# First expert layer of a two-layer decoder: float32 products on slots in expert order, replaced by three split passes, one listing of all slots and a collection by token

## The diff under test

Each weight is split once per expert by GpSimd into a rounded part and the rest (`split`), both fp32r, in rings of three experts; whole weights land in a ring of two, and a fetch waits for the split two experts before. Every float32 product with weights becomes three fp32r passes (high by high, high by low, low by high). The transposed rows and hidden rows are split by ScalarE and VectorE on their way out of PSUM. One listing of all 47 blocks is made ahead, from each token's four slots; GpSimd gathers the rows into a region that holds all blocks, 12 ahead of its fourth split and 8 ahead of each of the next, and the remaining splits follow the last gather. Results are stored by slot in DRAM, and after the last block each token's four rows are gathered (32 gathers) and added with their weights on VectorE. Lines that are removed are those of the kernel above; of the diff most of the added ones are shown. Left out are declarations, waits that only take a new name, and the counting of experts, which moves.

```diff
...
-W0RING, XGRING = 4, 4
+IN0 = 2 * KC * H0
+WCOLS0 = IN0 + (H0T + 1) * C
+W0RING = 3
 W0DMAS = 6
+GATHERS = 8
+SAFE0 = TOKENS // SLOTS
+PICKS = TOP0 * TILES
+ROUNDER = 12582912.0
...
-        pair, j, ring = e // 2, e % 2, e % W0RING
+        pair, j, ring = e // 2, e % 2, e % 2
         weights_in = self.weights_in[ring]
+        if e >= 2:
+            sp.wait_ge(self.ready, e - 1)
...
+        down = self.sources[2][pair]
+        sp.dma_start(self.whole[:, ring, IN0:IN0 + H0T * C], down[:, H0T * C * j:H0T * C * (j + 1)]).then_inc(weights_in, 16)
...
+    def split(self, pool, e):
+        ring, whole = e % W0RING, self.whole[:, e % 2, :]
+        pool.wait_ge(self.weights_in[e % 2], 16 * W0DMAS * (e // 2 + 1))
+        pool.tensor_tensor(self.high[:, ring, :], whole, self.k.one[:].broadcast_to([P, WCOLS0]), ALU.mult)\
+            .then_inc(self.rounded, 1)
+        pool.wait_ge(self.rounded, e + 1)
+        pool.tensor_tensor(self.low[:, ring, :], whole, self.high[:, ring, :].bitcast(F32), ALU.subtract)\
+            .then_inc(self.ready, 1)
...
+        pool.memset(self.whole[:, :, IN0 + H0T * C:], 0.0).then_inc(self.tail_set, 1)
...
-        pool.iota(self.lane_back[:], [[0, 1]], base=0, channel_multiplier=-1,
+        pool.iota(self.names[:], [[0, TOP0], [P, TILES]], base=0, channel_multiplier=1,
...
+        pool.memset(self.steps[:, 0:1], -1.0).then_inc(const_set, 1)
+        for e in range(2):
+            self.split(pool, e)
...
     def write_rows(self, sp, norm):
...
+        self.fetch(sp, W0RING)
         sp.wait_ge(norm.normed, TILES)
-        sp.dma_start(self.rows[0:TOKENS, 0:C].rearrange("(t p) c -> p t c", p=P), k.xn[:]).then_inc(self.rows_out, 16)
...
+        sp.dma_start(self.rows.rearrange("(t p) c -> p t c", p=P), self.k.xn[:]).then_inc(self.rows_out, 16)
+        sp.wait_ge(self.rows_out, 16)
...
+        xgt = [tmp(f"xgt{s}", [P, 2, KC, SLOTS], F32R) for s in range(2)]
+        ht = [tmp(f"ht{s}", [P, 2, H0T + 1, SLOTS], F32R) for s in range(2)]
...
+        pair_at = lambda j: PICKS * (SLOTS + j * BLOCKS0)
+        block_hit, table = [halves[:, pair_at(j):pair_at(j + 1)].rearrange("p (n b) -> p n b", b=BLOCKS0) for j in range(2)]
+        xg = region[:, 0:BLOCKS0 * C].rearrange("p (b c) -> p b c", c=C)
+        yg = region[:, 0:PICKS * C].rearrange("p (n c) -> p n c", c=C)
+        by_slot = nc.dram_tensor("e0_by_slot", (BLOCKS0 * SLOTS, C), F32, kind="Internal").ap()
...
+                pool.wait_ge(tables.rows_out, 16)
+                pool.wait_ge(ids_set, 1)
+                pool.wait_ge(experts_set, 1)
+                first, of = 0, W0RING
+                for upto in (*range(SAFE0 * 3 // 2, BLOCKS0, SAFE0), BLOCKS0):
+                    for b in range(first, upto):
+                        if b >= GATHERS:
+                            pool.wait_ge(xg_in[b % GATHERS], 16 * (b // GATHERS))
+                        pool.indirect_dma_start(out=xg[:, b, :], out_offset=None, in_=tables.rows[:, :],
+                                                in_offset=bass.IndirectOffsetOnAxis(ap=ids[:, b:b + 1], axis=0))\
+                            .then_inc(xg_in[b % GATHERS], 16)
+                    first = upto
+                    for e in range(of, of + 1 if upto < BLOCKS0 else E0):
+                        freed = pool.value_load(last_block[0:1, e - W0RING:e - W0RING + 1], min_val=1, max_val=BLOCKS0)
+                        pool.wait_ge(down_done, freed)
+                        tables.split(pool, e)
+                    of += 1
+
+                for j in range(4):
+                    pool.wait_ge(y_out[j], 16 * len(range(j, BLOCKS0, 4)))
+                pool.wait_ge(slots_set, 1)
+                pool.wait_ge(turned, BLOCKS0)
+                for t in range(TILES):
+                    for c in range(TOP0):
+                        n = TOP0 * t + c
+                        if n >= GATHERS:
+                            pool.wait_ge(yg_in[n % GATHERS], 16 * (n // GATHERS))
+                        pool.indirect_dma_start(out=yg[:, n, :], out_offset=None, in_=by_slot[:, :],
+                                                in_offset=bass.IndirectOffsetOnAxis(
+                                                    ap=slots[:, TILES * c + t:TILES * c + t + 1], axis=0))\
+                            .then_inc(yg_in[n % GATHERS], 16)
...
+                pe.wait_ge(tabled, 1)
+                for n in range(PICKS):
+                    if n % (PICKS // 2) == 0:
+                        pe.wait_ge(lanes_hit, n // (PICKS // 2) + 1)
+                    last = pe.matmul(k.ps[:, 4, 0:BLOCKS0], lane_hit[:, n, :], table[:, n, :], start=n == 0,
+                                     stop=n == PICKS - 1)
+                last.then_inc(listed, 1)
+
+                def turn(b):
+                    pe.wait_ge(xg_in[b % GATHERS], 16 * (b // GATHERS + 1))
...
+                    for n, (a, z) in enumerate(PASSES):
+                        if (c, a) == (0, 1):
+                            pe.wait_ge(xt_low, b + 1)
+                        for m in range(2):
+                            at = (KC * m + c) * H0
+                            w = (high, low)[z][:, bass.ds(expert_of[b] % W0RING, 1), at:at + H0]
+                            last = pe.matmul(k.ps[:, 2 * (b % 2) + m, 0:H0], xgt[a][:, b % 2, c, :],
+                                             w.rearrange("p a n -> p (a n)"), start=c == 0 and n == 0,
+                                             stop=c == KC - 1 and n == 2, skip_group_check=True)
...
+                    pe.wait_ge(ht_high, b + 1)
+                    if b >= 2:
+                        pe.wait_ge(y_ready, b - 1)
+                    for n, (a, z) in enumerate(PASSES):
+                        if a == 1:
+                            pe.wait_ge(ht_low, b + 1)
+                        for q in range(H0T + 1):
+                            rows, at = P if q < H0T else H0R, IN0 + q * C
+                            w = (high, low)[z][0:rows, bass.ds(expert_of[b] % W0RING, 1), at:at + C]
+                            last = pe.matmul(k.ps[:, 4 + 3 * (b % 2), 0:C], ht[a][0:rows, b % 2, q, :],
+                                             w.rearrange("p a n -> p (a n)"), start=n == 0 and q == 0,
+                                             stop=n == 2 and q == H0T, skip_group_check=True)
...
+                pe.wait_ge(ids_set, 1)
                 pe.wait_ge(experts_set, 1)
-                for i in range(-3, BLOCKS0 + 1):
+                pe.wait_ge(tail_zeroed, 1)
+                for i in range(-1, BLOCKS0 + 1):
                     if 0 <= i < BLOCKS0:
                         inward(i, 0)
                     if i >= 1:
                         turn_h(i - 1)
                     if 0 <= i < BLOCKS0:
                         inward(i, 1)
...
-                    if 0 <= i + 1 < BLOCKS0:
+                    if i + 1 < BLOCKS0:
                         turn(i + 1)
                         expert_of.append(pe.value_load(expert[0:1, i + 1:i + 2], min_val=0, max_val=E0 - 1))
                     if i >= 1:
...
-                def out_xt(b):
+                def high_xt(b):
                     act.wait_ge(turned, b + 1)
-                    act.activation(xgt[:, b % 2, :, :].rearrange("p c s -> p (c s)"), k.ps[:, 6, 0:KC * SLOTS], ACT.Copy)\
-                       .then_inc(xt_out, 1)
+                    if b >= 2:
+                        act.wait_ge(up_product, b - 1)
+                    act.activation(xgt[0][:, b % 2, :, :].rearrange("p c s -> p (c s)"), k.ps[:, 6, 0:KC * SLOTS], ACT.Copy)\
+                       .then_inc(xt_high, 1)
...
+                def high_ht(b):
                     act.wait_ge(h_turned, b + 1)
...
+                        act.wait_ge(down_done, b - 1)
+                    act.activation(ht[0][:, b % 2, :, :].rearrange("p q s -> p (q s)"), k.ps[:, 5, :], ACT.Copy)\
+                       .then_inc(ht_high, 1)
...
+                def store(b):
+                    act.wait_ge(y_ready, b + 1)
+                    act.dma_start(by_slot[b * SLOTS:(b + 1) * SLOTS, :], y[:, b % 4, :]).then_inc(y_out[b % 4], 16)
...
+                shift_add = lambda to, of, n: dve.tensor_tensor(to[:, :, 8:SPAN], of[:, :, 8:SPAN],
+                                                                of[:, :, 8 - n:SPAN - n], ALU.add)
+                link(shift_add(tally[0], chosen_pad, 1))
+                link(shift_add(tally[1], tally[0], 2))
+                link(shift_add(tally[0], tally[1], 4))
+                link(shift_add(tally[1], tally[0], 8))
+                for c in range(TOP0):
+                    last = dve.scalar_tensor_tensor(out=nth[:, c, :, :], in0=tally[1][:, :, 8:SPAN], scalar=float(c + 1),
+                                                    in1=chosen, op0=ALU.is_equal, op1=ALU.mult)
...
+                of_picks = lambda a: a[:].rearrange("p (o t) e -> p o t e", o=1).broadcast_to([P, TOP0, TILES, E0])
```

(145 more changed lines are left out.)

206 lines of the change are left out of this document (48 added, 158 removed).

## The computation

```python
logits = xf @ gate_inp.T
topv, topi = jax.lax.top_k(logits, K)                      # K = 4 of E = 16
w = jax.nn.softmax(topv.astype(jnp.float32), axis=-1)
dense_w = jnp.zeros((n, E), x.dtype).at[jnp.arange(n)[:, None], topi].set(w)
u = jnp.einsum('nc,ehc->neh', xf, W_up)                    # C = 256, H = 448
g = jnp.einsum('nc,ehc->neh', xf, W_gate)
h = jax.nn.silu(g) * u
y = jnp.einsum('neh,ech,ne->nc', h, W_down, dense_w)
```

## Baseline

| | |
|---|---|
| median of 3 runs | 1173.17 us (1172.34 to 1174.97) |
| the profiled execution | 1172.03 us, its span 1170.3 us |
| TensorE busy (PE) | 929.5 us, 79% of the span |
| weight loads (PEld) | 646.5 us, 55% |
| VectorE (DVE) | 696.6 us, 60% |
| ScalarE (ACT) | 449.4 us, 38% |
| GpSimd (POOL) | 334.6 us, 29% |
| mean granted TensorE clock | 0.815 of full speed |

### One profiled run, no edit

The page is one execution under the profiler, slowest core; times in us unless marked ns, Lnnn a source line. Parts: engine busy times, 40 slices in busy tenths (PEclk is TensorE's granted clock), DMA queues, the critical chain, the costliest instruction groups (busy, mean ns, idle before and its releaser), DMA issues. The chain is left out here.

```text
span 1170.3 us, 19404 instructions
## 1 busy us (share of the span) xinstructions
PE 929.5 (79%) x6474; PEld 646.5 (55%) x6487; DVE 696.6 (60%) x1595; ACT 449.4 (38%) x1270; POOL 334.6 (29%) x489
## 2 busy tenths in 40 slices
PE   8897534999999999366878989979968512599997
PEld 4696412656656655245656766767847401355554
DVE  3477776434444342162385585584583398788887
ACT  2342221333333333115876556556420022254453
POOL 0100002444434444244324104114000171244442
PEclk9999656999999999768566669678656755799999
DMA  4000630565554422200102102102001110143341
GB/s 136 5 1 1 189 127 22 142 154 136 129 133 98 94 47 40 65 26 1 38 1 45 31 1 47 30 1 54 22 9 30 33 67 0 68 130 125 123 133 49
DMA packets 85254, 75.58 MB, mean 65 GB/s; under 512 B 49302, under 2 KB 74134, under 8 KB 84918
## 3 DMA queue, kind: packets, MB, share of 16 engines
q1 hardware_dynamic: 76150, 61.82, 18.0%
q0 software_dynamic: 9024, 12.71, 6.3%
HBM read 59.56 MB, written 14.95 MB: 64 GB/s over the span
## 5 line engine op out<-in xcount | busy, mean ns | idle before, releaser
L896 PE MATMUL ps<-e_w,e_xgt 128*128 x376 | 163.7, 559 | 1.4 <-ACT e_xgt L946 1.4
L1553 ACT ACTIVATE a_e<-ps,a_nmax 128x128 f32<-128x128 f32 (+1 forms) x256 | 104.4, 422 | 105.0 <-DVE a_nmax L1628 104.8
L264 PE MATMUL ps<-ident,xn 128*128 128x128 f32 x96 | 23.1, 404 | 119.4 <-DVE xn L246 113.6
L1628 DVE TENSOR_REDUCE a_nmax<-ps 128x2 f32<-128x256 f32 (+1 forms) x128 | 65.3, 553 | 80.6 <-PE ps L1385 80.2
L1399 PE MATMUL ps<-ident,a_e 128*128 128x128 f32 x384 | 83.0, 377 | 28.1 <-ACT a_et L1567 19.1
L917 PE MATMUL ps<-e_w,e_ht 128*128 (+1 forms) x376 | 98.4, 392 | 0.8 <-ACT e_ht L956 0.8
L1860 POOL TENSOR_TENSOR e_wb<-e_staged,one 128x768 bf16<-128x768 f32 x48 | 72.1, 1503 | 88.5 <-PE ps L1953 88.5
L1049 DVE COPY e_id_back<-ps 128x2 f32<-128x2 f32 x47 | 7.5, 160 | 150.4 <-PE ps L875 150.4
L845 POOL DMA_INDIRECT e_total<-e_y,e_ids x47 | 74.5, 1586 | 69.9 <-ACT e_y L964 56.8
L896 PEld LDWEIGHTS ps<-e_w,e_xgt 128*128 128x128 f32 x376 | 64.9, 192 | 53.6 <-issue 53.6
L837 POOL DMA_INDIRECT e_xg<-e_rows,e_ids x47 | 47.9, 1020 | 157.5 <-DVE e_ids L1052 126.9
(11 more groups left out here) (266 smaller groups left out, 1898.4 us busy)
## 6 DMA issues: line engine op xcount, KB each, us to landing
e_staged<-in_e_w SPq DMA_DIRECT2D x48, 384.0 KB, 3.0
e_w<-in_e_gate SPq DMA_DIRECT2D x16, 384.0 KB, 3.4
e_w<-in_e_up SPq DMA_DIRECT2D x16, 384.0 KB, 5.0
e_w<-in_e_down SPq DMA_DIRECT2D x16, 384.0 KB, 5.1
a_de<-a_dg SPq DMA_DIRECT2D x16, 128.0 KB, 3.3
a_blk<-a_de SPq DMA_DIRECT2D x4, 512.0 KB, 3.5
a_dy<-a_inv SPq DMA_DIRECT2D x4, 512.0 KB, 2.6
a_xtri<-a_dy SPq DMA_DIRECT2D x16, 128.0 KB, 3.7
```

The costliest lines, as they stand in the source:

```text
L896: last = pe.matmul(k.ps[:, 2 * (b % 2) + m, 0:H0], xgt[:, b % 2, c, :], w[:, bass.ds(expert_of[b] % W0RING, 1), at:at + H0].rearrange("p a ...
L1553: last = act.activation(e[:, at % 2, i, cols], bank[:, cols], ACT.Exp, bias=nmax[:, kind, head + i, t:t + 1], accum_out=den[:, kind, b % 2 ...
L1628: dve.tensor_reduce(nmax[:, kind, head:head + 2, t], pair[:, :, cols], AX.X, ALU.max, negate=True)\
```

## Expected

The prediction took TensorE to set the pace in the first expert layer, busy 282 of 284 us. Its terms, -53 + 20 + 13 + 25 = +5 us, gave 1178 us, with a range of 1152 to 1202 us.

## Measured

Change in run time: +7.4%.

The changed kernel takes 1262.6 us (median of 4 runs, 1261.83 to 1262.95) against 1174.07 us before (1172.34 to 1180.49): a ratio of 1.0742, with a 95% interval of 1.0701 to 1.0784. It is slower by 88.5 us. The span of the profiled execution grew from 1170.3 to 1261.1 us, by 90.8.

| stretch | before, us | after, us | difference |
|---|---|---|---|
| cross attention, from its first vector operation to the next norm | 29.8 | 49.9 | +20.0 |
| that norm and the router, up to the expert layer | 16.6 | 23.6 | +7.1 |
| routing and listing, up to the first product with weights | 20.2 | 26.7 | +6.6 |
| the 47 blocks, to the end of the last product | 286.8 | 300.2 | +13.3 |
| the tail, to the next layer's norm | 15.7 | 54.0 | +38.3 |

The account below looks back on a forecast made before the run.

Parts of the forecast that it names:

- -53 on TensorE: First expert layer: a block falls from 6.0 to about 4.9 us, so 47 blocks save some 53 us.
- +20 for waits on the splits: Up to expert 8, GpSimd needs 117 us plus waits, TensorE wants that expert after about 100: stalls about 20 us.
- +13 in the head: Ahead of the blocks: cross attention some 4 us later, normalisation some 5 more, listing about 4 more: 13 us.
- +25 in the tail: Last product to next norm: 15.5 us becomes about 40 with a store and 32 gathers of 1.02 us: 25 more.
- the price of the down products of 256 columns: Expert blocks, way down: a split pass costs 0.13 us at 256 columns, so twelve take 1.6 us or less.
- its eight records on the way down, taken as 1.7 us: Expert block of the kernel before: the eight float32 records of 256 columns take about 1.7 us.
- The forecast for the inward products: Expert blocks, inward: a split pass of 448 columns costs 0.20 us, so twelve take 2.4 us or less.
- an overlap without a size: Expert blocks: the twelve inward and twelve down passes take 2.4 and 1.6 us, or less where they overlap.
- 9 of them by splits beside the cross attention and the norm: Head: two splits end the cross attention some 4 us later; the third, beside the normalisation, adds some 5 more.
- The row that the forecast used: Normalisation in the head: eight vector operations took 8.41 us beside GpSimd passes, priced as some 5 us more.
- The single listing: Head, ahead of the blocks: the one listing's wide comparisons add about 4 us.
- The forecast of about 40 us for the whole tail: Last product to the next norm: a store and 32 gathers of 1.02 us follow, about 40 us.

## Looking back

### Why the forecast had the right side and a far too small size

The forecast was 1178 us, 5 us slower, as a sum of -53 on TensorE, +20 for waits on the splits, +13 in the head (all ahead of the blocks) and +25 in the tail (all behind them). Measured were 88.5 us more (1262.6 against 1174.1).

The main cause is that the three split passes hardly made TensorE faster (a block went from 6.0 to 5.69 us, some 15 us over 47 blocks where 53 were forecast), while everything they brought along cost time. The hidden size of 448 leaves 64 rows for the last of four products on the way down, and between products on 128 rows each such product is dear: four products of 256 columns take 0.86 us. With that product on 128 rows, the upper 64 zero, four take 0.47 us, and the changed kernel falls from 1262.6 to 1216.0 us: 46.6 of the 88.5 us. The other 42 stayed. Where nothing else held TensorE, the 47 blocks fell from 271.3 to 216.6 us by this alone. That is a loss of 55 us, about the size of the gain that was forecast. Before, one product in each block had 64 rows; the three passes make it three. The largest of the costs beside it are the collection at the end, 38 us more, the first three splits beside VectorE, 27 us, and the later splits, 29 us of the blocks.

Point by point:

- **The block was forecast to fall from 6.0 to about 4.9 us; it fell to 5.69.** The step that failed is the price of the down products of 256 columns, taken as 0.13 us from the first attention, where every product has 128 rows. Here they take 0.21. The kernel before already showed it: its eight records on the way down, taken as 1.7 us, took 2.0 (348.07 to 350.08), as the three distances at the two on 64 rows were about 0.31 us in place of 0.22. Neither the address of the weights, which comes from a register (with constants a block stayed at 5.69 us), nor the length of the load (189 ns in the fast form as well) is the reason. What the timelines show is that the loads of the product on 64 rows and of the one behind it start together with their products, where a load between products on 128 rows starts 0.11 us ahead. The forecast for the inward products, 0.20 us at 448 columns, held. The forecast's own terms add up to 5.05 us for a block; the rest, down to 4.9, was an overlap without a size. With 128 rows throughout, the block took 4.51 us, better than forecast, at 0.12 us for each of the twelve. The Trainium skill, in "TensorEngine Tiling (Array Packing)", section "Key Properties", says that changing the tiling mode drains TensorE; the trace agrees, with 0.20 us into the product on 64 rows and 0.32 us from it to the next one, in place of 0.12. That a product on 64 rows is such a change of mode is not shown by more than these distances.

- **TensorE was forecast to wait about 20 us for the splits; the waits came as forecast, but a lower clock came with them.** The trace shows 19.7 us of waits, and a granted clock of 0.86 over the first 113 us of blocks, where TensorE idled in between. With the fetches and splits of experts 3 to 15 left out the clock was 1.00 from 12 us behind the first product on, and the blocks took 29 us less, the kernel 24.6 us less (1238.0). The forecast had no term for the 9 us between 19.7 and 29. They fit the clock: behind the wait that ended at 299.61 us TensorE worked 5.3 us at 0.50 and got through 16 products and transposes, where a later window shows 45 in 8.4 us at 1.00. No run separated the clock from the waits. GpSimd makes eight gathers at 1.25 us between two splits of 11 us, 21 us for each expert, where TensorE was through with one after about 14 us (resumed at 299.61 us, waiting again from 313.5). The last wait for a split ended at 341.66 us, while the last gathers were running; behind them it never waited for one again. That the waits came to the forecast's 20 us is luck: gathers were slower than forecast (1.25 us from start to start, not 1.02) and so was TensorE (5.69 us for a block, not 4.9), and with all rows used, at 4.51 us for a block, the waits were 35.5 us. Another order of gathers and splits wasn't tried.

- **The head was forecast to grow by 13 us, 9 of them by splits beside the cross attention and the norm; these two grew by 27.** The forecast priced a slowdown of long operations and the end of GpSimd's work. In fact VectorE's shortest operations stood still: on eight numbers in each partition, 0.17 us alone, they took up to 5.97 us, each to the end of the GpSimd pass beside it, and they hang on one another. Six such operations stood 27.5 us above 0.17 each. The row that the forecast used, 8.41 us for eight operations, held the same: six took 0.41 us, and two, 2.89 and 3.65 us, ended with GpSimd's two passes. Taken as 5 us more for the whole row, it hid that an operation caught by a pass can wait for its end, however short it is. The norm's statistics beside the same passes kept their 2.71 and 0.62 us. With the first three splits on ScalarE (their low part zero, the third fetch left out) both stretches were back at 29.6 and 16.5 us, and the kernel took 1236.8 us. The Trainium skill, in "SBUF — State Buffer", section "Who interferes with whom", says that a vector operation with two inputs in SBUF, or one in a two-port mode, contends with a pass of GpSimd that reads SBUF, and that the later one blocks fully; the trace agrees, down to the ends that coincide within 0.03 us. The single listing was forecast at about 4 us more and cost 6.6.

- **The tail was forecast to grow by 25 us; it grew by 38.** The kind was right, and the size of two terms was off. Gathers in a row start 1.25 us apart, not 1.02 (the mean busy time of one in the kernel before), which is 7 us more over 32. The forecast of about 40 us for the whole tail left some 7 us for all the rest, which took 14: 3 to the first gather, 2 from the last one to the end of the additions, and 9 for the switch of stages. That switch isn't new, but it took about 5 us before, from the landing of the rows read back (5.1 us behind 485.19) to the norm at 495.13; why it takes 9 now is open. With half of the gathers the tail fell from 54.0 to 32.7 us (one run).

What is left open: 5.5 us of the 90.8 lie in stretches with an unchanged program, ahead of the cross attention and in the second layer. The runs differ by as much there, and no cause was sought. The single effects don't add up to the whole, as a faster TensorE waits longer for the splits. No run combined the repairs, so it isn't shown whether three passes can beat the float32 products in this layer.

### What to carry to other kernels

Take the price of a product from rows of the same shape, rows and columns both: before splitting a contraction into more passes, look for pieces that don't fill 128 rows, and try them filled with zeros, since for the 64 rows here that alone was worth 47 us. Put no long GpSimd pass beside a chain of short VectorE operations on SBUF before a trace has shown which of them wait: here operations of 0.17 us waited up to 5.97 us for the pass beside them, while the norm's statistics did not. And price a helper engine by its cadence, not by its sum: eight gathers and a split came to 21 us here, against the time that one expert's blocks take.

### What the runs showed of the hardware that was not expected

A product on 64 rows among products on 128 costs more than a full one: 0.86 us for three full ones and one of 64 rows, 0.47 for four full ones, at 256 columns and a granted clock of 1.00. The load records are 0.19 us long in both cases, so the length of a load doesn't tell whether it is hidden; its start against that of its product does (together with it at 403.75 us for 64 rows, 0.11 us ahead among products on 128), and the distance between the starts of products. A gather of 128 rows keeps GpSimd for 0.95 us, but gathers in a row start 1.25 us apart.
